# A two-layer transformer: maxima rows, key gathers, output copies and the rotary weight preparation moved between engines

**Profiler page.** The page is one execution under the profiler, slowest core; times in us unless marked ns, Lnnn a source line. Parts: engine busy times, 40 slices in busy tenths (PEclk is TensorE's granted clock), DMA queues, the critical chain, the costliest instruction groups (busy, mean ns, idle before and its releaser), DMA issues. The chain is left out here.

```text
span 1649.1 us, 44211 instructions
## 1 busy us (share of the span) xinstructions
PE 1381.9 (84%) x15744; PEld 1100.1 (67%) x15744; DVE 1138.1 (69%) x4095; ACT 798.6 (48%) x1969; POOL 743.5 (45%) x1085
## 2 busy tenths in 40 slices
PE   1688888847999997968999999999854787866998
PEld 0466666735666665946778777778643666656998
DVE  5567766478888754658887878877545666656777
ACT  1355554634555543415565556565432665543332
POOL 3776774145444311136666666666436444230000
PEclk9899999867999997979999999999975999967999
DMA  4423331036555410010000000000005444200000
GB/s 124 124 79 89 100 89 36 2 114 180 153 159 166 147 39 1 1 39 2 2 1 2 2 2 2 2 1 2 2 7 137 131 128 129 60 1 4 17 16 16
DMA packets 79768, 95.17 MB, mean 58 GB/s; under 512 B 11281, under 2 KB 70993, under 8 KB 74200
## 3 DMA queue, kind: packets, MB, share of 16 engines
q1 hardware_dynamic: 72488, 90.13, 18.9%
q10 hardware_dynamic: 7088, 2.51, 0.6%
HBM read 70.10 MB, written 21.00 MB: 55 GB/s over the span
## 5 line engine op out<-in xcount | busy, mean ns | idle before, releaser
L1233 POOL TENSOR_TENSOR rot_qk<-rot_turns 128x512 f32<-128x512 f32 x128 | 163.8, 1280 | 160.9 <-DVE rot_turns L1354 157.9
L602 ACT ACTIVATE cross_expT<-cross_scoreB 128x512 f32<-128x512 f32 x256 | 151.5, 600 | 131.6 <-PE cross_scoreB L792 117.9
L723 DVE CUSTOM_DVE_ANT_0 self_seen<-self_scoreA,v_causal 128x128 bf16<-128x128 f32 x512 | 113.5, 281 | 79.4 <-PE self_scoreA L792 79.4
L1271 ACT COPY rot_pT<-rot_turn 128x512 f32<-128x512 f32 x128 | 81.8, 639 | 161.5 <-PE rot_out L1432 156.3
L1224 POOL TENSOR_TENSOR rot_probs<-rot_probs,rot_inv 128x512 f32<-128x512 f32 x128 | 132.9, 1040 | 24.7 <-DVE rot_inv L1317 22.5
L1251 ACT ACTIVATE rot_probs<-rot_score,rot_negmax 128x128 f32<-128x128 f32 x512 | 142.1, 435 | 0.0
L723 DVE CUSTOM_DVE_ANT_0 cross_seen<-cross_scoreA,cross_mask_q 128x128 bf16<-128x128 f32 x512 | 117.4, 286 | 34.6 <-PE cross_scoreA L792 34.6
L716 DVE TENSOR_REDUCE cross_negmax<-cross_scoreA 128x4 f32<-128x512 f32 x128 | 87.5, 688 | 73.1 <-PE cross_scoreA L792 71.3
L1354 DVE TENSOR_TENSOR rot_turns<-rot_proj,v_rope_cos 128x512 f32<-128x512 f32 x128 | 87.8, 686 | 56.0 <-PE rot_proj L1007 55.9
L792 PE MATMUL cross_scoreA<-cross_ks,cross_qs 125*128 125x128 bf16 x1024 | 104.5, 228 | 21.3 <-DMA cross_ks<-mask_scratch 8.3
L505 POOL TENSOR_SCALAR_AFFINE_SELECT self_expT<-self_expT 128x512 f32<-128x512 f32 x128 | 80.4, 634 | 70.9 <-ACT self_expT L602 70.0
(11 more groups left out here) (306 smaller groups left out, 4007.5 us busy)
## 6 DMA issues: line engine op xcount, KB each, us to landing
stack_scratch<-cross_part SPq DMA_DIRECT2D x32, 384.0 KB, 2.6
cross_qs<-stack_scratch SPq DMA_DIRECT2D x64, 192.0 KB
cross_ks<-stack_scratch SPq DMA_DIRECT2D x64, 192.0 KB
stack_scratch<-self_part SPq DMA_DIRECT2D x16, 384.0 KB
self_qs<-stack_scratch SPq DMA_DIRECT2D x32, 192.0 KB
self_ks<-stack_scratch SPq DMA_DIRECT2D x32, 192.0 KB
v_w_up<-in_L_ffn_up_weights SPq DMA_DIRECT2D x9, 512.0 KB, 6.7
v_w_down<-in_L_ffn_down_weights SPq DMA_DIRECT2D x9, 512.0 KB, 7.5
```

The lines of the kernel that those rows point to most:

```text
L602: act.activation(expT[:, j % 4, :], scoreB[j % 2][:], ACT.Exp).then_inc(exp_done, 1)
L723: dve.tensor_tensor_reduce(seen[:, (8 * k + u) % 3, i, :], scoreA[u % 2][:, i * S:(i + 1) * S], hidden, -1.0, 3e38, ALU.add, ALU.min, to[: ...
L1233: pool.tensor_tensor(qk[:, n % 2, u % 2, u // 2], turns[:, i % 2, 0], turns[:, i % 2, 1, ::-1, :], ALU.add).then_inc(rotated, 1)
L1271: act.copy(pT[:, un % 2, :], turnb[:]).then_inc(pT_ready, 1)
```

**Old kernel.**

| what | value |
|---|---|
| time, median of 3 | 1643.57 us (1642.95 to 1644.01) |
| the profiled execution | 1650.84 us, span 1649.1 us, mean granted TensorE clock 0.932 |
| TensorE matmul busy | 1381.9 us (84%) |
| VectorE busy | 1138.1 us (69%) |
| ScalarE busy | 798.6 us (48%) |
| GpSimd busy | 743.5 us (45%) |
| HBM | 55 GB/s over the span |

**Computes.**

```python
x = x + L0_attn(layernorm(x))            # "self": causal, heads of 8, then gelu and Wf
x = x + L0_xattn(layernorm(x), ctx, mask)  # "cross 1" (kind cross0): mask of S x S, heads of 8, then wo
x = x + L0_ffn(layernorm(x))             # W_exp, butterfly, gelu, butterfly, W_con
x = x + L1_attn(layernorm(x))            # rotary, heads of 64: wq, wk, wv with biases bq, bk, bv
x = x + L1_xattn(layernorm(x), ctx, mask)  # "cross 2" (kind cross1): mask of keys alone, heads of 8
x = x + L1_ffn(layernorm(x))             # router and 8 experts, and a shared one

def narrow(q, k, v):                     # per sequence and head
    s = q @ k.T + mask
    return exp(s - max(s)) @ v / sum(exp(s - max(s)))
```

**Modification.** Four things are done.

- In self and cross 2 SyncE issues the DMA of the maxima rows, after other work of its queue; in cross 1 ScalarE still does.
- In cross 2 SyncE gathers a pair's queries and keys in the step that writes their parts, after the first maxima DMA of that step, in place of the step after. In self the second sequence's maxima DMA stands between the gathers of queries and of keys.
- In each sub-step ScalarE's copy of outb (and, in cross 1, of the turned output) comes ahead of the exponential.
- The last row of each rotary matrix is loaded spread over 127 partitions, and GpSimd subtracts it in place from the matrix, whose last row is loaded as the bias. ScalarE and VectorE split it from there, a whole matrix a step. TensorE and lateb have no part in it.

Cut to its core:

```diff
--- before.py
+++ after.py
@@ -354,10 +354,11 @@
-            late_part = lambda t: (LATE[(t - NP - 1) // 2], (t - NP - 1) % 2) if 0 <= t - NP - 1 < 2 * len(LATE) else None
+            late_matrix = lambda t: t - NP - 1 if 0 <= t - NP - 1 < len(LATE) else None
+            half_of = lambda i, half: whole_weights(v, i)[:, half * 512:(half + 1) * 512]
...
@@ -412,28 +413,51 @@
+            def max_rows(n, b):
+                sp.wait_ge(front_emptied, filled(f"max{b}", n))
+                sp.dma_start(qs[MAXROW:MAXROW + 3, n % LANES, :, b * S:(b + 1) * S], mT[:, n % 2, b, :]).then_inc(
+                    m_rows[b][n % 2], 16)
+            def write_parts(n):
+                sp.wait_ge(part3, n + 1)
+                if has(n - 2):
+                    sp.wait_ge(stacked[(n - 2) % LANES], STACKED * ((n - 2) // LANES + 1))
+                sp.dma_start(scratch[n % 2].rearrange("s c d h t -> (d h) (s c) t"),
+                             part[:, n % 2].rearrange("p s c t -> p (s c) t")).then_inc(scr_written[n % 2], 16)
+            def lane_free(n):
+                if n < LANES:
+                    set_rows(n)
+                sp.wait_ge(scr_written[n % 2], 16 * (n // 2 + 1))
+                if has(n - LANES):
+                    sp.wait_ge(b_ready, 8 * (n - LANES + 1))
...
-                n = t - 2
-                if has(n):
-                    r = n % LANES
-                    if n < LANES:
-                        set_rows(n)
-                    sp.wait_ge(scr_written[n % 2], 16 * (n // 2 + 1))
-                    if has(n - LANES):
-                        sp.wait_ge(b_ready, 8 * (n - LANES + 1))
-                    stack_queries(n, r)
-                    stack_keys(n, r)
-                n = t - 1
-                if has(n):
-                    sp.wait_ge(part3, n + 1)
-                    if has(n - 2):
-                        sp.wait_ge(stacked[(n - 2) % LANES], STACKED * ((n - 2) // LANES + 1))
-                    sp.dma_start(scratch[n % 2].rearrange("s c d h t -> (d h) (s c) t"),
-                                 part[:, n % 2].rearrange("p s c t -> p (s c) t")).then_inc(scr_written[n % 2], 16)
+                if kind == "cross1":
+                    if has(t - 1):
+                        write_parts(t - 1)
+                else:
+                    if has(t - 2):
+                        lane_free(t - 2)
+                        stack_queries(t - 2, (t - 2) % LANES)
+                    if own and has(t - 4):
+                        max_rows(t - 4, 1)
+                    if has(t - 2):
+                        stack_keys(t - 2, (t - 2) % LANES)
+                    if has(t - 1):
+                        write_parts(t - 1)
...
+                if kind == "cross1":
+                    if has(t - 4):
+                        max_rows(t - 4, 1)
+                    if has(t - 1):
+                        lane_free(t - 1)
+                        stack_queries(t - 1, (t - 1) % LANES)
+                        stack_keys(t - 1, (t - 1) % LANES)
...
@@ -443,6 +467,8 @@
+                if not masked and has(t - 3):
+                    max_rows(t - 3, 0)
...
@@ -453,10 +479,12 @@
-                            sp.dma_start(whole_weights(v, i), a[name]).then_inc(late_loaded[i], 16)
+                            sp.dma_start(whole_weights(v, i)[0:P - 1], a[name][0:P - 1]).then_inc(late_loaded[i], 16)
+                            sp.dma_start(whole_weights(v, i)[P - 1:P], a["L1_attn_b" + name[1]]).then_inc(late_loaded[i], 16)
...
-                                sp.dma_start(bias_half(v, i, half), a["L1_attn_b" + name[1]][:, half * 512:(half + 1) * 512]
-                                             ).then_inc(late_loaded[i], 16)
+                                sp.dma_start(last_spread(v, i, half), a[name][P - 1:P, half * 512:(half + 1) * 512].to_broadcast(
+                                    [P - 1, 512])).then_inc(late_loaded[i], 16)
...
@@ -539,6 +567,11 @@
+                    if u in (1, 3) and masked and late_matrix(t) is not None:
+                        i, half = late_matrix(t), (u - 1) // 2
+                        pool.wait_ge(late_loaded[i], 16 * 4)
+                        pool.tensor_tensor(half_of(i, half)[0:P - 1], half_of(i, half)[0:P - 1], last_spread(v, i, half),
+                                           ALU.subtract).then_inc(less_done, 1)
...
@@ -554,9 +587,10 @@
                 act.copy(mT[:, n % 2, b, :], frontb[0:3 * H, 0:S]).then_inc(front_emptied, 1)
-                act.wait_ge(front_emptied, filled(f"max{b}", n))
-                act.dma_start(qs[MAXROW:MAXROW + 3, n % LANES, :, b * S:(b + 1) * S], mT[:, n % 2, b, :]).then_inc(
-                    m_rows[b][n % 2], 16)
+                if masked:
+                    act.wait_ge(front_emptied, filled(f"max{b}", n))
+                    act.dma_start(qs[MAXROW:MAXROW + 3, n % LANES, :, b * S:(b + 1) * S], mT[:, n % 2, b, :]).then_inc(
+                        m_rows[b][n % 2], 16)
...
@@ -592,24 +626,26 @@
+                    if u == 0 and masked and has(t - 6):
+                        copy_onT(t - 6, 1)
+                    if u == 3 and has(t - 5):
+                        copy_out(t - 5, 1)
                     if u == 5 and masked and has(t - 5):
                         copy_onT(t - 5, 0)
+                    if u == 7 and has(t - 4):
+                        copy_out(t - 4, 0)
                     if has(e):
...
                         act.activation(expT[:, j % 4, :], scoreB[j % 2][:], ACT.Exp).then_inc(exp_done, 1)
-                    if u == 0 and masked and has(t - 6):
-                        copy_onT(t - 6, 1)
...
-                    if u == 3 and has(t - 5):
-                        copy_out(t - 5, 1)
...
@@ -638,10 +674,10 @@
-                    if u == 5 and masked and late_part(t):
-                        name, half = late_part(t)
-                        act.wait_ge(less_done, t - NP)
-                        act.activation(of_part(name, 0, half), lateb[:], ACT.Copy, scale=late_scale[name]).then_inc(highs, 1)
+                    if u in (4, 6) and masked and late_matrix(t) is not None:
+                        i, half = late_matrix(t), (u - 4) // 2
+                        act.wait_ge(less_done, 2 * i + half + 1)
+                        act.activation(of_part(LATE[i], 0, half), half_of(i, half), ACT.Copy, scale=late_scale[LATE[i]]).then_inc(highs, 1)
...
@@ -650,8 +686,6 @@
-                    if u == 7 and has(t - 4):
-                        copy_out(t - 4, 0)
...
@@ -749,11 +783,11 @@
-                    if u == 7 and masked and late_part(t):
-                        name, half = late_part(t)
-                        dve.wait_ge(highs, t - NP + 1)
-                        dve.scalar_tensor_tensor(of_part(name, 1, half), lateb[:], late_scale[name],
-                                                 of_part(name, 0, half).bitcast(F32), ALU.mult, ALU.subtract).then_inc(lows, 1)
+                    if u in (5, 7) and masked and late_matrix(t) is not None:
+                        i, half = late_matrix(t), (u - 5) // 2
+                        dve.wait_ge(highs, 2 * i + half + 2)
+                        dve.scalar_tensor_tensor(of_part(LATE[i], 1, half), half_of(i, half), late_scale[LATE[i]],
+                                                 of_part(LATE[i], 0, half).bitcast(F32), ALU.mult, ALU.subtract)
...
@@ -916,15 +950,6 @@
-                    if u == 3 and masked and late_part(t):
-                        name, half = late_part(t)
-                        i, at = LATE.index(name), slice(half * 512, (half + 1) * 512)
-                        pe.wait_ge(late_loaded[i], 16 * 3)
-                        pe.wait_ge(highs, 1)
-                        if t > NP + 1:
-                            pe.wait_ge(lows, t - NP - 1)
-                        pe.matmul(lateb[:], v["less_last"][:], whole_weights(v, i)[:, at], start=True, stop=False)
-                        pe.matmul(lateb[:], v["last_row"][:], bias_half(v, i, half), start=False, stop=True).then_inc(less_done, 1)
...
@@ -1018,10 +1043,11 @@
-def bias_half(v, i, half):
-    if i == 2:
-        return v["down_even" if half else "up_even"][0:1, :]
-    return v["w_down"][0:1, 1, half * 512:(half + 1) * 512] if i else v["products"][0:1, half, :]
+def last_spread(v, i, half):
+    return [v["w_down"][0:P - 1, 1, half * FH:(half + 1) * FH], v["products"][0:P - 1, half, :],
+            v["down_even" if half else "up_even"][0:P - 1, :]][i]
...

```

More of the change, by code:

```diff
@@ L356, in narrow_attention @@
             lateb = bank("lateb")
-            down_turned, up_high, less_done, highs, lows = (sem("down_turned"), sem("up_high"), sem("less_done"),
-                                                            sem("highs"), sem("lows"))
-            late_part = lambda t: (LATE[(t - NP - 1) // 2], (t - NP - 1) % 2) if 0 <= t - NP - 1 < 2 * len(LATE) else None
+            down_turned, up_high, less_done, highs = (sem("down_turned"), sem("up_high"), sem("less_done"),
```

(3 more changed lines are left out.)

**Forecast.** TensorE was taken as the busiest engine in self and cross 2, and as full in cross 1 until the last pair. Gains of 36 + 10 less 4 us made 42 us, giving 1602 us, range 1583 to 1622.

**Outcome.** Slower: a run takes 5.9% more time than it did.

| | kernel before | kernel after |
|---|---|---|
| median of the runs beside each other | 1643.26 us (4 runs) | 1739.59 us (4 runs, 1737.94 to 1740.85) |
| ratio | | 1.0588, 95% interval 1.0569 to 1.0606 |
| profiled execution | 1650.84 us, clock 0.932 | 1740.85 us, clock 0.902 |

What follows compares the result with a forecast made beforehand.

Steps and rivals of the forecast that it cites:

- the rotary matrices leave TensorE, 10 us gained: Cross 1: 24 matmuls, some 15 us, leave TensorE and GpSimd takes the subtraction; 10 us expected on the path.
- The copies ahead of the exponential, self: Self: ScalarE's copy of outb before the exponential removes TensorE's 19.2 us of waits; three quarters taken as gained.
- the maxima DMA off ScalarE: Self and cross 2: DMA issues that leave ScalarE shorten its queue as well; no size of its own.
- The copies ahead, cross 2: Cross 2: ScalarE's copy of outb before the exponential removes TensorE's 28.8 us of waits; three quarters taken as gained.
- 4 us for the rows: Cross 2: maxima rows queue on SyncE behind about 1 MB of gathers; 4 us added to TensorE's 9.1 us wait.
- The strongest way to a slower kernel: SyncE's 64 row transfers each make TensorE wait 0.8 us longer behind gathers: 51 us added, 1649 us; slower had chance 0.05.

**Why the prediction was wrong.**

**The main cause.** The change was 96 us slower because the rotary weight matrices and their spread rows are loaded with DMAs over 127 partitions. Such a DMA ran on one of the 16 DMA engines: for 30 us from 570 us on, the trace has a DMA share of 0.07 and 26 GB/s, where loads of 128 rows showed a share of 0.80 and 266 GB/s. The 3.12 MB took about 110 us of SyncE's queue, and the last gathers of cross 1 stood behind them, so that TensorE waited 79.8 us for one gather; the section with cross 1 grew by 97.2 us. The original kernel with nothing changed but three loads cut into 127 rows and 1 row took 50 us more (1696.0 against 1646.1 us). The changed kernel with its matrices loaded in 112 and 15 rows, and its spread rows over 128 partitions ("both loads mended" below), took 1628.4 us, 111 us less than the change and 0.88% less than before.

**The step that failed: "the rotary matrices leave TensorE, 10 us gained".** The sum priced what was taken from TensorE and what GpSimd gets, but gave the new loads no price at all: neither their 3.12 MB in place of 1.57 MB, nor their shape, nor what stands behind them in the queue. In place of 10 us gained, the section with cross 1 lost 97.2 us. The compute part was sized well as far as one execution of each shows. With both loads mended, that section is 9.1 us shorter than with the matrices made on TensorE (324.8 against 333.9 us); between the medians it is 5.7 us, which is not clear of noise. A second effect of the late loads shows that in-order engines pass a stall on: GpSimd waited 36.7 us for the first matrix, ScalarE 25.3 us for GpSimd, and with it its copies for the attention, for which TensorE waited 24.0 us, against 2.6 us before.

```profile
POOL v_w_up L573 <- DMA v_w_down<-in_wqT: 36.7, 1, 36.7
POOL v_w_up L573 <- DMA v_products<-in_wkT: 31.7, 1, 31.7
```

```profile
ACT v_wqT L680 <- POOL v_w_up L573: 25.3, 1, 25.3
```

**The copies ahead of the exponential, self: size right, reason half right.** Three quarters of 19.2 us, 14 us, were forecast; setup and self became 14.7 us shorter in the changed kernel, or 13.1 us against the 306.5 us of the original with only its loads cut. All waits of TensorE before it writes outb were 22.7 us before, 14.7 us with both loads mended and the copies put back behind the exponential, and 6.8 us with the copies ahead. The section lengths at a granted clock of 0.99 to 1.00 say the same: 306.5 us, 299.7 us and 293.4 us. So the copies' place gives about half, some 6 us. The other half, some 7 us, came with the maxima DMA off ScalarE, each issue of which held that engine for 0.73 us, and the forecast named this only as an extra. A kernel with the copies moved and the DMA left on ScalarE in self was not run, so that the second half is due to these issues is argued and not shown.

**The copies ahead, cross 2: the wait went, its time did not.** 21.6 us (three quarters of 28.8 us) less 4 us for the rows were forecast, some 18 us. TensorE's wait for the copy disappeared from cross 2, yet rotary and cross 2 together became no shorter: 753.5 us in the changed kernel and 746.2 us with both loads mended, against 746.2 us before. One term of the sum was much too small, and one was missing.

- The wait for the maxima rows, which now go through SyncE's queue behind the write and the gathers, grew from 9.1 to 36.8 us (31.1 us with both loads mended) where 4 us were forecast. 7 us of this come with the copies' place alone, since TensorE then reaches the rows sooner: with both loads mended and the copies put back behind the exponential the wait was 24.1 us. The rest of the growth comes with SyncE's queue or with the gathers one step earlier. These two were not separated, as a kernel with the gathers' old place was not run.
- The forecast had no term for the clock. For the same 2286 matmuls from the start of cross 2 to the router, TensorE was busy for 155.8 us at a granted clock of 0.91 before, for 164.5 us at 0.86 in the changed kernel and for 162.9 us at 0.88 with both loads mended. That is 7 to 9 us more work time, as much as or more than the 1 to 7 us by which the waits for copy and rows together fell (37.9 us before, 36.8 and 31.1 us after). With the rows of cross 2 back on ScalarE's queue these waits together stayed as they were (17.4 and 14.0 us against 31.1 us), but TensorE was busy for only 156.3 us, at 0.90, in the one execution profiled, and the kernel took 1620.2 in place of 1628.4 us. Why the clock is lower with the rows on SyncE stays open. The waits are then fewer and longer, up to 7.0 us in place of 1.6 us, and that fits.

**The other side.** The strongest way to a slower kernel was said to be the maxima rows behind gathers, to 1649 us. The direction holds, but it was worth 28 us of waits in cross 2 and nothing in self (0.8 us). What made the kernel slower was another queueing: gathers behind slow loads.

**What to carry to other kernels.**

Before a load is cut to drop a row, look at how many partitions are left: with 127 in place of 128 the traffic in the stretch of the loads fell from 266 to 26 GB/s, and loading 112 and 15 rows, and a spread over 128 partitions of which the last is never read, gave it all back. A DMA share near 1/16 with a steady low rate, and issues of 5 to 15 us on a queue that otherwise needs 0.3 us, are how this looks in a profile. When work moves from a compute engine, price the loads it brings as well, and what stands behind them in the same queue; and when a wait is removed, look for the next wait of the same engine, here the maxima rows, and at the granted clock, before the whole of it is counted. Two executions are best compared at like clocks: in self 296.3 and 293.4 us were the same code at 0.98 and 1.00.

**What the runs showed of the hardware.**

- A single DMA engine moved rows of 2 and 4 KB from HBM at 25 to 27 GB/s, in the changed kernel, in the one with only the matrices at 127 rows, and in the original with three loads cut; with 128 rows, or 112 with 15, the DMA engines together moved 262 to 267 GB/s in the stretch of the same loads.
- While the loads ran on one DMA engine, the issues on SyncE were held up themselves: it stood up to 19.01 us in the issue of a row of 4 KB (below, the original kernel with the loads cut), where such an issue took 0.25 us with both loads mended. Everything behind it in program order waited, the gathers too, though the DMA share was 0.07 meanwhile. That a full queue is the reason is not shown.

```profile
579.17 0.28 SPq L456 DMA_DIRECT2D v_w_up<-in_wkT  x1
579.49 18.74 SPq L457 DMA_DIRECT2D v_w_up<-in_wkT  x1
598.28 1.20 SPq L459 DMA_DIRECT2D v_w_down<-in_L_attn_bk  x2
599.51 0.27 SPq L456 DMA_DIRECT2D v_w_down<-in_wvT  x1
599.83 19.01 SPq L457 DMA_DIRECT2D v_w_down<-in_wvT  x1
```

- The granted TensorE clock falls in such a stall: from 600 to 680 us in the changed kernel it was 0.52, that is nearly all at its lower level of 1.2 GHz, with TensorE busy for 4.9 of 80 us. When matmuls ran again, from 684 to 690 us, it was still 0.50, and from 690 to 700 us 0.95.
- A lower clock goes with shorter waits too when they come back in every step. With both loads mended, each of the five stretches of 20 us from 1288 to 1388 us (cross 2) had a granted clock of 0.91; in the kernel before, five of the six from 1290 to 1410 us had 1.00. The waits for the rows in the first were up to 6.5 us long, those for the copies in the second up to 1.6 us.
